# Half of the last chunk's masks added by VectorE, and the first chunk's work reordered, in a graph layer on one core

## The chip, the cores and the metric

The kernel runs on one core of a Trainium2 chip. The metric is the device time of one execution in microseconds. TensorE does the matrix products, VectorE and ScalarE the element-wise work, GpSimd (POOL in the profile) some of it and the issue of accumulating transfers, SyncE (SP) the issue of the plain ones.

## The reference

`x` is 4096 x 128, `adj` a sparse 4096 x 4096 matrix of positive numbers with a full diagonal.

```python
coefs = exp(-evals * max(t, 1e-8))[:, None]
x = layernorm(x + adj @ (coefs * (adj.T @ x)))          # spectral layer
Wh = x @ W
e = leaky_relu((Wh @ a[:128])[:, None] + (Wh @ a[128:])[None, :], 0.2)
e = where((adj > 0) | eye, e, -9e15)                    # attention layer
x = layernorm(x + softmax(e, axis=1) @ Wh)
```

## The kernel before

**Stage one** (to about 190 us) streams `adj` once and forms `adj.T @ x`. **Stage two** streams it again in eight groups (`GROUPS`) of 512 rows: TensorE transposes each 128 x 512 tile, multiplies it, and ScalarE and GpSimd make an int8 mask of it that goes to DRAM (`mask_dram`). The rows of a group are normalised, turned and projected while the next group runs.

**The attention stage** starts inside the last group of stage two. It works on four chunks (`CHUNKS`, `c` = 0 to 3) of 1024 destination rows, and in each on 32 tiles `t` of 128 source rows. A score tile is 128 x 1024 fp32 in SBUF. Two tiles are a pair `j`. The steps for one tile:

- `lift`: the score without mask goes into the score tile. VectorE does it in one instruction (line 1141). For the tiles in `POOL_TILES`, ScalarE first writes a bent score (`bend`, line 936) and GpSimd subtracts it from the shift (line 541).
- `add_mask` (line 548): when both tiles of a pair are lifted, GpSimd issues one accumulating transfer that adds the pair's int8 mask from DRAM to the 1 MB of scores in SBUF.
- `exponent` (line 926) on ScalarE, when the pair's transfer has landed.
- `attend` (line 764) on TensorE: four matmul instructions a tile, summed over the 32 tiles in two PSUM banks of 512 columns. Chunks 0 to 2 sum in banks 0 and 1 (tiles 24 to 31 of chunk 0 in 2 and 3), the last one in 2 and 3.

Score tiles are shared by the chunks, so `lift(c, t)` waits until TensorE has used tile `t` of chunk `c - 1`.

The **shift** of a chunk needs, for each destination row, the nearest unmasked source. For it every mask pair is read back once as a *pen* (256 KB, line 405, issued by SyncE into one of eight places, `pen_place`), and VectorE folds its two halves into a running minimum (`take_nearest`, lines 1193 to 1204; `take_both` folds a pair). `TASKS` is the order of the folds: those in `BACK_TASKS` happen in stage two at the steps of `FOLD_STEPS`, `FIRST_TASKS` in chunk 0, `LATE_TASKS` in chunks 1 and 2 at the tiles of `LATE_STEPS`; there the running minimum is in PSUM banks 2 and 3. When a chunk's folds are complete, TensorE turns the result (`turn_nearest`, line 705), VectorE reduces it (`find_least`, line 1147), TensorE spreads it (`spread_least`, line 714), and VectorE makes the shift (`make_shift`, lines 1155 and 1159) and a copy for GpSimd (`keep_shift`, line 1176). No tile of a chunk is lifted before its shift is there, with one exception: tiles 0 to 23 of chunk 0 use a first shift, and their sum is scaled later (ScalarE lines 992 and 998, VectorE `scale_first_sum`, line 1307) and joined to the other (`join_sums`, line 1262).

At the end of a chunk ScalarE copies the two banks out (`copy_attended`, line 972; for chunk 1 right after the chunk's last exponential, for chunk 2 after the third exponential of chunk 3). TensorE turns each 512-row block (line 637), VectorE divides by the sum, adds the rows of `x` and takes statistics in five steps (`finish_attention`, lines 1243 to 1105), ScalarE centres and scales in four pieces each (lines 868 and 876, at tiles 22, 23, 26 and 27 of the last chunk), and SyncE writes the output rows (line 455) and reads the next rows of `x` (line 451).

Every engine works through its own instructions in the order written, and waits on semaphores.

Of the kernel before, what the change touches and what calls it, by code (L numbers as in the profile page):

```python
# [35 lines left out]
def build(nc, x, adj, evals, t, W, a, out):  # L36
# [5 lines left out]
    ALU = mybir.AluOpType  # L42
# [30 lines left out]
    HAND_PAIRS = {0: (), 1: (), 2: (), 3: ()}  # L73

    def others(c, wanted):
# [6 lines left out]
        3: others(3, lambda t: t % 5 in (2, 4)),  # L82
# [9 lines left out]
    def chunk_tasks(c, pairs):  # L92
        return [(c, j) for j in pairs]

    THIRD = 8
# [5 lines left out]
        6: chunk_tasks(0, (8, 9)) + chunk_tasks(1, (8, 9)) + chunk_tasks(2, range(THIRD)) + chunk_tasks(0, (10, 11)),  # L101
        7: chunk_tasks(1, (10, 11)) + chunk_tasks(0, (12, 13)),
    }
    FIRST_TASKS = chunk_tasks(1, (12, 13)) + chunk_tasks(0, (14, 15)) + chunk_tasks(1, (14, 15))
    LATE_TASKS = {1: chunk_tasks(2, range(THIRD, PAIRS)) + chunk_tasks(3, range(4)), 2: chunk_tasks(3, range(4, PAIRS))}
# [7 lines left out]
        7: (6, 7, 8, 11, 27, 28, 29, 30),  # L113
    }
    LATE_STEPS = {1: (7, 8, 9, 11, 12, 13, 15, 16, 18, 20, 22, 24),
                  2: (0, 2, 4, 6, 8, 10, 12, 14, 16, 18, 20, 22)}
# [39 lines left out]
    HAND_PLACES = (5, 6)  # L156
# [18 lines left out]
    with ExitStack() as ctx:  # L175
# [175 lines left out]
        hand_masked = sem("hand_masked")  # L351
        left_attended = sem("left_attended")
# [9 lines left out]
        def _(sp):  # L362
# [32 lines left out]
            def load_pens(n):  # L395
# [7 lines left out]
                if n == IN_FIRST:  # L403
                    sp.wait_ge(factor_used, 1)
                sp.dma_start(pen_places[pen_place(n)], mask_dram[j, c, :, :, :]).then_inc(pens_in[pen_place(n)], 16)

            def load_hand(h):
                c, j = HANDS[h]
                if h < len(HAND_PLACES):
                    sp.wait_ge(nearest_turned, 2)  # L410
                else:
                    sp.wait_ge(hand_masked, 2 * (h - len(HAND_PLACES) + 1))
                sp.dma_start(pen_places[HAND_PLACES[h % 2]], mask_dram[j, c, :, :, :]).then_inc(hand_in[h % 2], 16)

# [42 lines left out]
            n = load_many_pens(max(IN_BACK + 2 - n, 0))  # L457
# [37 lines left out]
        def _(pool):  # L495
# [66 lines left out]
            for c in range(CHUNKS):  # L562
                masks_written(2 * c + 1)
                for j in range(len(EARLY_ADDS) if c == 0 else 0, PAIRS):
# [3 lines left out]
                    add_mask(c, j)  # L568
# [8 lines left out]
        def _(pe):  # L577
# [172 lines left out]
            def attend(c, t, sides=(0, 1)):  # L750
# [25 lines left out]
            for c in range(CHUNKS):  # L776
                for t in range(TILES):
# [4 lines left out]
                    if c == 0:  # L782
# [6 lines left out]
                        if t == 8:  # L789
                            pe.wait_ge(src_ready, GROUPS)  # L790
                            turn_nearest(0, 1)
                        if t == 10:
# [22 lines left out]
        def _(act):  # L815
# [107 lines left out]
            def exponent(c, t):  # L923

                act.wait_ge(mask_added[t // 2], 16 * (c + 1))
# [39 lines left out]
            def copy_attended(i):  # L965
# [5 lines left out]
                bank = (2 if i // 2 == JOINED else 0) + i % 2  # L971
# [3 lines left out]
            for c in range(CHUNKS):  # L975
                for t in range(len(EARLY_PROBS) if c == 0 else 0, TILES):
# [27 lines left out]
                    if c > 0:  # L1004
                        if t == 2 and c == JOINED:
# [20 lines left out]
        def _(dve):  # L1026
# [102 lines left out]
            def lift(c, t):  # L1129
# [5 lines left out]
                else:  # L1135
# [148 lines left out]
            lifts(18, 19)  # L1284
# [3 lines left out]
            take_both(n + 5)  # L1288
            n += len(FIRST_TASKS)
# [18 lines left out]

            for c in range(1, CHUNKS):
                finish = iter(())  # L1310
                for t in range(TILES):
                    if t not in POOL_TILES[c]:
                        lift(c, t)
                    if c == 1 and t == 2:
                        scale_first_sum()
                    if c == 1 and t == 6:
                        join_sums()
                    if t == 14 and c < JOINED:
# [3 lines left out]
                    if 14 <= t <= 18 or 20 <= t <= 24:  # L1322
# [4 lines left out]
                    if c + 1 < CHUNKS and t in (27, 28):  # L1327
                        find_least(c + 2, t - 27)
# [3 lines left out]
            for i in range(GROUPS - 4, GROUPS):  # L1332
# [24 lines left out]
```

## Time and profile before

| | |
|---|---|
| median of three runs | 811.49 us (809.36 to 813.34) |
| profiled execution | 812.62 us, span 810.9 us |
| TensorE busy | 755.3 us, 93% |
| VectorE busy | 645.9 us, 80% |
| ScalarE busy | 607.4 us, 75% |
| GpSimd busy | 414.4 us, 51% |
| accumulating transfers (64 pairs) | 67.11 MB, 30.4% of 16 DMA engines' span |
| TensorE clock, mean granted | 0.983 |

Busy shares are means over stages with different limits; the stage that matters here is the one from about 500 us on. Matmuls are pipelined and their ends modelled, so a busy TensorE is judged by the spacing of its instructions. Times are counted from the first instruction.

### The profile page before, as it was taken

The page shows a single profiled execution, that of the slowest core. Times are in us where ns is not written, and L with a number is a line of the kernel's source. Part 1 is how long each engine was busy: PE and PEld are TensorE (multiplying, and loading weights), DVE is VectorE, ACT ScalarE, POOL GpSimd, SP SyncE. Part 2 cuts the span into 40 slices and gives each one's busy share as a digit, 9 for nine tenths or more (in the row PEclk, how much of TensorE's full clock was granted, in tenths as well). Part 3 has the DMA queues.
Part 4 walks back from the last instruction along what each step waited for, and adds up shares of the span by engine and source line. Part 5 has one row for each costly group of instructions (what it writes and reads, how often), then busy time and mean ns, then how long its engine had stood idle before and what let it go on. Part 6 is the DMA issues. An engine that isn't in the chain of part 4 may idle for free.

```text
span 810.9 us, 10818 instructions
## 1 busy us (share of the span) xinstructions
PE 755.3 (93%) x3350; PEld 518.4 (64%) x3350; DVE 645.9 (80%) x878; ACT 607.4 (75%) x903; POOL 414.4 (51%) x296
## 2 busy tenths in 40 slices
PE   4999999999999999999999999989888598999994
PEld 3788888888888888778886665545333253454441
DVE  4999999998765676779899968888689988989702
ACT  5788888887877878667776657868676787888584
POOL 1000000004676766668777568811966779679900
PEclk9999999999999999999999999999999989999998
DMA  8999999996889898879989885994999999999992
GB/s 329 416 415 417 415 417 416 415 411 260 275 289 304 285 317 276 293 272 323 340 288 334 280 293 145 270 274 116 265 306 301 273 298 296 293 291 285 288 284 73
DMA packets 100228, 246.05 MB, mean 303 GB/s; under 512 B 5810, under 2 KB 59220, under 8 KB 83796
## 3 DMA queue, kind: packets, MB, share of 16 engines
q1 hardware_dynamic: 90624, 178.28, 61.0%
q0 software_dynamic: 9216, 67.11, 30.4%
q8 instruction: 22, 0.36, 0.2%
q14 instruction: 26, 0.21, 0.1%
q10 hardware_dynamic: 340, 0.08, 0.0%
HBM read 174.15 MB, written 20.97 MB: 241 GB/s over the span
## 4 chain that ended last, share of the span: by engine, by line
PE 54%; DMA 14%; DVE 10%; issue 9%; POOL 8%; ACT 3%; SPq 1%; DVEq 0%; ACTq 0%; POOLq 0%
PE ps L588 21%; PE ps L630 10%; PE ps L764 8%; PE ps L733 8%; DMA mask_dram<-mask 7%; POOL mask L518 5%; DMA late_rows<-mask_dram 4%; PE ps L624 4%; DVE ps L1200 3%; DMA turned_pens<-mask_dram 2%; DVE nearest L1193 1%; PE ps L714 1%; POOL late_rows L541 1%; POOL late_rows L548 1%; DMA work<-in_adj 1%
## 5 line engine op out<-in xcount | busy, mean ns | idle before, releaser
L518 POOL TENSOR_SCALAR mask<-adjT_high 128x512 int8<-128x512 f32 x104 | 171.2, 1649 | 259.7 <-ACT adjT_high L954 249.5
L1042 DVE TENSOR_TENSOR adjT_low<-ps,adjT_high 128x512 fp32r<-128x512 f32 x200 | 133.7, 685 | 54.4 <-ACT adjT_high L954 53.7
L1042 DVE TENSOR_TENSOR split_low<-work,split_high 128x1024 fp32r<-128x1024 f32 x128 | 156.2, 1225 | 17.7 <-ACT split_high L836 6.8
L836 ACT ACTIVATE split_high<-work 128x1024 fp32r<-128x1024 f32 x128 | 135.4, 1061 | 35.1 <-PE ps L588 27.4
L733 PEld LDWEIGHTS ps<-ident,work 128*128 128x128 f32 x1024 | 126.9, 141 | 49.8 <-issue 26.5
L954 ACT ACTIVATE adjT_high<-ps 128x512 fp32r<-128x512 f32 x200 | 117.2, 597 | 48.9 <-PE ps L733 44.8
L733 PE MATMUL ps<-ident,work 128*128 128x128 f32 x1024 | 153.5, 273 | 0.0
L764 PE MATMUL ps<-work,values 128*128 128x512 f32 x256 | 116.9, 609 | 7.5 <-ACT work L926 7.5
L764 PE MATMUL ps<-late_rows,values 128*128 128x512 f32 x256 | 114.7, 600 | 5.1 <-ACT late_rows L926 4.9
L588 PE MATMUL ps<-split_high,adjT_high 128*128 128x512 f32 x256 | 100.8, 394 | 10.9 <-DVE split_low L1042 10.9
L588 PE MATMUL ps<-split_high,adjT_low 128*128 128x512 f32 x256 | 100.3, 392 | 0.0
L588 PE MATMUL ps<-split_low,adjT_high 128*128 128x512 f32 x256 | 100.3, 392 | 0.0
L630 PE MATMUL ps<-adjT_high,split_high 128*128 128x512 f32 x200 | 95.5, 477 | 5.0 <-DVE adjT_low L1042 4.7
L764 PEld LDWEIGHTS ps<-work,values 128*128 128x128 f32 x256 | 48.5, 194 | 67.6 <-issue 53.8
L764 PEld LDWEIGHTS ps<-late_rows,values 128*128 128x128 f32 x256 | 47.7, 192 | 67.4 <-issue 51.9
L926 ACT ACTIVATE work<-work,bias_dst 128x1024 f32<-128x1024 f32 x64 | 70.8, 1143 | 23.8 <-DMA work<-mask_dram 23.8
L926 ACT ACTIVATE late_rows<-late_rows,bias_dst 128x1024 f32<-128x1024 f32 x64 | 70.6, 1137 | 23.9 <-DMA late_rows<-mask_dram 23.9
L630 PE MATMUL ps<-adjT_low,split_high 128*128 128x512 f32 x200 | 78.8, 394 | 0.0
L630 PE MATMUL ps<-adjT_high,split_low 128*128 128x512 f32 x200 | 78.0, 390 | 0.0
L541 POOL TENSOR_TENSOR late_rows<-base_rows,late_rows 128x1024 f32<-128x1024 f32 x25 | 71.4, 2936 | 0.1
L541 POOL TENSOR_TENSOR work<-base_rows,work 128x1024 f32<-128x1024 f32 x22 | 63.0, 2949 | 7.6 <-DVE base_rows L1176 7.6
L920 ACT ACTIVATE mask<-adjT_high 128x512 int8<-128x512 f32 x96 | 60.0, 625 | 7.5 <-DMA mask_dram<-mask 7.5
(112 smaller groups left out, 1163.3 us busy)
## 6 DMA issues: line engine op xcount, KB each, us to landing
work<-in_adj SPq DMA_DIRECT2D x64, 1024.0 KB, 11.3
work<-in_adj SPq DMA_DIRECT2D x32, 2048.0 KB, 9.4
work<-mask_dram POOLq DMA_DIRECT2D x32, 1024.0 KB, 10.3
late_rows<-mask_dram POOLq DMA_DIRECT2D x32, 1024.0 KB, 8.8
mask_dram<-mask SPq DMA_DIRECT2D x64, 256.0 KB, 8.6
turned_pens<-mask_dram SPq DMA_DIRECT2D x34, 256.0 KB, 4.3
pens<-mask_dram SPq DMA_DIRECT2D x30, 256.0 KB, 5.1
x_rows<-in_x SPq DMA_DIRECT2D x32, 64.0 KB, 8.4
```

Source lines behind the costliest of these rows:

```text
L518: nc.gpsimd.tensor_scalar(mask[:, batch % MASKS, first:first + GW], turned_part(g, k), 0.0, None, ALU.is_le).then_inc(masks_pool, 1)
L541: nc.gpsimd.tensor_tensor(halves(score_tile(t)), base_rows[:, c % 2, :, :], halves(score_tile(t)), ALU.subtract).then_inc(lifted_pool, 1)
L588: mm = nc.tensor.matmul(ps[:, 2 * q + b, :], xs[:, s, :], adjs[:, cols], start=(first and s == 0 and n == 0), stop=(last and s == SLOTS - ...
L624: nc.tensor.matmul(ps[:, 4 + g % 2, :], filtered[:, m, :], adjT_whole[:, m % 4, :], start=(m == 0), stop=(m == TILES - 1)).then_inc(adjT_u ...
L630: mm = nc.tensor.matmul(ps[:, 4 + g % 2, :], ys[:, m, :], adjs, start=(m == 0 and n == 0), stop=(m == TILES - 1 and n == 2))
L733: mm = nc.tensor.transpose(ps[:, k % 4, u * P:(u + 1) * P], work[:, s, c:c + P], ident[:, :])
L764: mm = nc.tensor.matmul(ps[:, bank + b, :], values[:, t, :], score_tile(t)[:, b * GW:(b + 1) * GW], start=(t in starts), stop=(t in stops))
L836: nc.scalar.activation(piece_parts(q)[0], work[:, s, q * PIECE:(q + 1) * PIECE], ACT.Copy)\
L920: nc.scalar.activation(mask[:, batch % MASKS, first:first + GW], turned_part(g, k), ACT.Relu, bias=1.0, scale=-1.0 / TINY).then_inc(masks_ ...
L926: nc.scalar.activation(score_tile(t), score_tile(t), ACT.Exp, bias=bias_dst[:, t:t + 1], scale=-SCALE)\
L954: nc.scalar.activation(part[:, k % 4, :], ps[:, k % 4, :], ACT.Copy)\
L1042: return nc.vector.tensor_tensor(low, whole, high.bitcast(fp32), ALU.subtract)
```

## The change

Eight of the last chunk's sixteen pairs (2, 4, 6, 8, 10, 12, 14, 15) get their mask from VectorE: it lifts a tile into PSUM banks 2 and 3, and a second instruction adds the int8 pen to it and writes the score tile. SyncE loads these pens into four places. GpSimd lifts 11 of the other 16 tiles. Since banks 2 and 3 are taken, the last chunk sums in banks 0 and 1. `copy_attended` of chunk 1 moves behind the third exponential of chunk 2. Two fold tasks move from the late chunks to stage two, the late pens rotate over six places instead of four, and in chunk 0 the lifts, folds and shifts come in another order. The scaling and joining of the first sum come some tiles later, and the first finish of the last chunk comes between its last tiles.

```diff
-    HAND_PAIRS = {0: (), 1: (), 2: (), 3: ()}
+    HAND_PAIRS = {0: (), 1: (), 2: (), 3: (2, 4, 6, 8, 10, 12, 14, 15)}
...
-        3: others(3, lambda t: t % 5 in (2, 4)),
+        3: others(3, lambda t: t % 2 == 1 or t % 8 == 6),
...
-    THIRD = 8
+    THIRD = 10
...
-        7: chunk_tasks(1, (10, 11)) + chunk_tasks(0, (12, 13)),
+        7: chunk_tasks(1, (10, 11)) + chunk_tasks(2, (8, 9)) + chunk_tasks(0, (12, 13)),
...
-        7: (6, 7, 8, 11, 27, 28, 29, 30),
+        7: (6, 7, 8, 11, 14, 17, 20, 23, 27, 28, 29, 30),
...
-    LATE_STEPS = {1: (7, 8, 9, 11, 12, 13, 15, 16, 18, 20, 22, 24),
-                  2: (0, 2, 4, 6, 8, 10, 12, 14, 16, 18, 20, 22)}
+    LATE_STEPS = {1: (9, 10, 11, 12, 13, 14, 15, 16, 18, 20, 22),
+                  2: (0, 2, 4, 6, 8, 10, 12, 14, 16, 18, 20)}
...
-        return (2, 3, 0, 1)[(n - IN_FIRST) % 4]
+        return (5, 6, 0, 1, 2, 3)[(n - IN_FIRST) % 6]
...
-    HAND_PLACES = (5, 6)
+    HAND_PLACES = (5, 6, 0, 1)
...
             def load_hand(h):
...
                 if h < len(HAND_PLACES):
                     sp.wait_ge(nearest_turned, 2)
+                    sp.wait_ge(nearest_taken, 2 * len(TASKS))
...
-            n = load_many_pens(max(IN_BACK + 2 - n, 0))
+            n = load_many_pens(max(IN_BACK + 4 - n, 0))
...
-                    add_mask(c, j)
+                    if j not in HAND_PAIRS[c]:
+                        add_mask(c, j)
...
-                bank = 2 if part == 1 or c == JOINED else 0
+                bank = 2 if part == 1 else 0
...
-                    if c == 2:
-                        pe.wait_ge(sumT_ready, GROUPS + 4)
+                    if c > 1:
+                        pe.wait_ge(sumT_ready, GROUPS + 2 * c)
...
-                        if t == 12:
+                        if t == (12 if c < JOINED else 20):
                             turn_attended(2 * c - 1)
...
+                if t // 2 in HAND_PAIRS[c]:
+                    act.wait_ge(hand_masked, 2 * HANDS.index((c, t // 2)) + t % 2 + 1)
...
-                        if t == 2 and c == JOINED:
+                        if t == 2 and c > 1:
                             copy_attended(2 * c - 2)
                             copy_attended(2 * c - 1)
...
-                if c == 1:
-                    copy_attended(2 * c)
-                    copy_attended(2 * c + 1)
...
+                by_hand = t // 2 in HAND_PAIRS[c]
+                if by_hand:
+                    dve.wait_ge(nearest_taken, 2 * len(TASKS))
+                    done = 2 * HANDS.index((c, t // 2)) + t % 2
+                    if done > 0:
+                        dve.wait_ge(hand_masked, done)
                 nc.vector.scalar_tensor_tensor(
-                    halves(score_tile(t)), halves(slope_src[:, c * CHUNK:(c + 1) * CHUNK]), slope_dst[:, t:t + 1],
+                    ps[:, 2:4, :] if by_hand else halves(score_tile(t)),
+                    halves(slope_src[:, c * CHUNK:(c + 1) * CHUNK]), slope_dst[:, t:t + 1],
                     first_shift if early else shift, ALU.min, ALU.add).then_inc(lifted_vector, 1)
...
-            lifts(18, 19)
+            lifts(18, 19, 20, 21)
             for b in range(2):
                 find_least(1, b)
             take_both(n + 4)
-            take_both(n + 5)
-            n += len(FIRST_TASKS)
...
             make_shift(0, 1)
-            lifts(20, 21)
+            take_both(n + 5)
+            n += len(FIRST_TASKS)
+            lifts(22, 23, 24, 25)
             for b in range(2):
                 find_least(2, b)
-            lifts(22, 23)
             keep_shift(0)
...
-            lifts(24, 25, 26, 28, 30)
+            lifts(26, 28, 30)
...
+            def add_pen(c, t):
+                h = HANDS.index((c, t // 2))
+                place = h % len(HAND_PLACES)
+                dve.wait_ge(hand_in[place], 16 * (h // len(HAND_PLACES) + 1))
+                dve.wait_ge(lifted_vector, lifts_by("vector", c, t))
+                nc.vector.scalar_tensor_tensor(halves(score_tile(t)), halves(pen_places[HAND_PLACES[place]][:, t % 2, :]),
+                                               1.0, ps[:, 2:4, :], ALU.mult, ALU.add).then_inc(hand_masked, 1)
...
+                    if t // 2 in HAND_PAIRS[c]:
+                        add_pen(c, t)
-                    if c == 1 and t == 2:
+                    if c == 1 and t == 6:
                         scale_first_sum()
-                    if c == 1 and t == 6:
+                    if c == 1 and t == 8:
                         join_sums()
-                    if t == 14 and c < JOINED:
+                    if t == (14 if c < JOINED else 28):
                         finish = finish_attention(2 * c - 2)
...
-                    if c + 1 < CHUNKS and t in (27, 28):
-                        find_least(c + 2, t - 27)
+                    if c + 1 < CHUNKS and t in (26, 27):
+                        find_least(c + 2, t - 26)
...
-            for i in range(GROUPS - 4, GROUPS):
+            for _ in finish:
+                pass
+            for i in range(GROUPS - 3, GROUPS):
```

## Rows read from the trace of the kernel before

**Rows 1.** Windows: stretch, busy time by engine, granted clock, DMA share, GB/s.

```profile
547.00:568.00 21.00, 21.00 (x80) 11.73 (x79) 16.96 (x19) 18.28 (x19) 2.96 (x4) 1.00 0.43 112
...
568.00:587.00 19.00, 16.09 (x37) 6.21 (x35) 12.74 (x13) 12.54 (x13) 17.71 (x12) 1.00 0.99 269
...
657.00:690.00 33.00, 30.79 (x72) 13.46 (x71) 28.39 (x25) 26.05 (x26) 30.60 (x18) 0.95 1.04 300
```

**Rows 2.** Timeline, TensorE: start, us, work, count, idle before and releaser.

```profile
676.15 12.27 PE L764 MATMUL ps<-work,values 128*128 128x512 f32 x24 [2.21 <-ACT work L926]
...
720.66 20.77 PE L764 MATMUL ps<-late_rows,values 128*128 128x512 f32 x48
741.26 10.46 PE L764 MATMUL ps<-work,values 128*128 128x512 f32 x24
...
793.60 5.60 PE L764 MATMUL ps<-late_rows,values 128*128 128x512 f32 x12 [1.22 <-ACT late_rows L926]
```

**Rows 3.** Windows, four microseconds after a wait of TensorE.

```profile
676.00:680.00 4.00, 3.85 (x6) 1.69 (x7) 3.87 (x4) 4.00 (x5) 4.00 (x3) 0.62 1.07 304
```

**Rows 4.** Timeline, ScalarE: exponentials, copies, a centring.

```profile
577.09 2.19 ACT L926 ACTIVATE late_rows<-late_rows,bias_dst 128x1024 f32<-128x1024 f32 x2 [1.18 <-DMA late_rows<-mask_dram]
...
691.55 2.19 ACT L926 ACTIVATE work<-work,bias_dst 128x1024 f32<-128x1024 f32 x2 [1.22 <-DMA work<-mask_dram]
...
700.34 2.19 ACT L926 ACTIVATE work<-work,bias_dst 128x1024 f32<-128x1024 f32 x2 [1.22 <-DMA work<-mask_dram]
...
740.11 1.15 ACT L926 ACTIVATE work<-work,bias_dst 128x1024 f32<-128x1024 f32 x1 [0.41 <-DMA work<-mask_dram]
741.46 0.60 ACT L972 ACTIVATE sumT<-ps 128x512 f32<-128x512 f32 x1 [0.21 <-PE ps L764]
...
743.77 2.19 ACT L926 ACTIVATE work<-work,bias_dst 128x1024 f32<-128x1024 f32 x2 [0.19 <-DMA work<-mask_dram]
...
777.23 1.15 ACT L926 ACTIVATE late_rows<-late_rows,bias_dst 128x1024 f32<-128x1024 f32 x1 [1.45 <-DMA late_rows<-mask_dram]
778.28 1.26 ACT L868 ACTIVATE x_rows<-x_rows,minus_mean 128x128 f32<-128x128 f32 x4
...
792.40 2.19 ACT L926 ACTIVATE late_rows<-late_rows,bias_dst 128x1024 f32<-128x1024 f32 x2 [1.20 <-DMA late_rows<-mask_dram]
```

**Rows 5.** DMA issues from 577 to 738 us: count, KB each, median us to landing.

```profile
turned_pens<-mask_dram SPq DMA_DIRECT2D x12, 256.0 KB, 7.6
pens<-mask_dram SPq DMA_DIRECT2D x12, 256.0 KB, 9.4
```

**Rows 6.** Timeline, VectorE: last group of stage two and chunk 0.

```profile
508.37 5.22 DVE L1141 SCALAR_TENSOR_TENSOR work<-slope_src,slope_dst,turned 128x1024 f32<-128x1024 f32 x4 [5.15 <-PE ps L733]
...
542.30 2.70 DVE L1193 SCALAR_TENSOR_TENSOR nearest<-turned_pens,minus_dst,nearest 128x1024 f32<-128x1024 int8 x2 [1.52 <-DMA turned_pens<-mask_dram]
...
562.65 1.29 DVE L1147 TENSOR_REDUCE least<-ps 128x4 f32<-128x512 f32 x2 [3.57 <-PE ps L705]
```

**Rows 7.** Timeline, GpSimd: the lift and the mask of pair 12.

```profile
567.62 2.37 POOL L541 TENSOR_TENSOR late_rows<-base_rows,late_rows 128x1024 f32<-128x1024 f32 x1
...
571.27 0.88 POOL L548 DMA_DIRECT2D late_rows<-mask_dram  x1 [1.29 <-DVE late_rows L1141]
```

**Rows 8.** Timeline, VectorE: scaling, folds, the last chunk's lifts, a finish.

```profile
587.95 3.85 DVE L1307 TENSOR_TENSOR turned<-turned 128x1024 f32<-128x1024 f32 x1 [7.10 <-ACT turned L998]
...
597.46 1.29 DVE L1195 TENSOR_SCALAR ps<-turned_pens,minus_dst 128x1024 f32<-128x1024 int8 x1 [1.23 <-DMA turned_pens<-mask_dram]
...
611.72 5.54 DVE L1200 SCALAR_TENSOR_TENSOR ps<-turned_pens,minus_dst,ps 128x1024 f32<-128x1024 int8 x4
...
724.78 12.00 DVE L1141 SCALAR_TENSOR_TENSOR work<-slope_src,slope_dst,ps 128x1024 f32<-128x1024 f32 x10
...
752.42 1.12 DVE L1249 SCALAR_TENSOR_TENSOR x_rows<-ps,one_over_sum,x_rows 128x127 f32<-128x127 f32 x4
```

**Rows 9.** Timeline, SyncE: the write of output rows ahead of the last chunk.

```profile
720.20 0.38 SPq L455 DMA_DIRECT2D out<-x_rows  x1
```

More of the change, by code:

```diff
@@ L100, in build @@
         5: chunk_tasks(1, (5,)) + chunk_tasks(0, (6, 7)) + chunk_tasks(1, (6, 7)),
-        6: chunk_tasks(0, (8, 9)) + chunk_tasks(1, (8, 9)) + chunk_tasks(2, range(THIRD)) + chunk_tasks(0, (10, 11)),
-        7: chunk_tasks(1, (10, 11)) + chunk_tasks(0, (12, 13)),
+        6: chunk_tasks(0, (8, 9)) + chunk_tasks(1, (8, 9)) + chunk_tasks(2, range(8)) + chunk_tasks(0, (10, 11)),
+        7: chunk_tasks(1, (10, 11)) + chunk_tasks(2, (8, 9)) + chunk_tasks(0, (12, 13)),
     }
     FIRST_TASKS = chunk_tasks(1, (12, 13)) + chunk_tasks(0, (14, 15)) + chunk_tasks(1, (14, 15))
-    LATE_TASKS = {1: chunk_tasks(2, range(THIRD, PAIRS)) + chunk_tasks(3, range(4)), 2: chunk_tasks(3, range(4, PAIRS))}
+    LATE_TASKS = {1: chunk_tasks(2, range(THIRD, PAIRS)) + chunk_tasks(3, range(5)), 2: chunk_tasks(3, range(5, PAIRS))}
     TASKS = [task for g in range(2, GROUPS) for task in BACK_TASKS[g]]         + FIRST_TASKS + LATE_TASKS[1] + LATE_TASKS[2]
@@ L351, in build @@
         hand_masked = sem("hand_masked")
+        hand_in = [sem(f"hand_in{i}") for i in range(len(HAND_PLACES))]
         left_attended = sem("left_attended")
@@ L402, in load_pens @@
                     sp.wait_ge(setup_done, 1)
-                if n == IN_FIRST:
+                elif pen_place(n) in (5, 6):
+                    sp.wait_ge(nearest_turned, 2)
+                if n == IN_FIRST + 4:
                     sp.wait_ge(factor_used, 1)
@@ L408, in load_hand @@
                 c, j = HANDS[h]
+                place = h % len(HAND_PLACES)
                 if h < len(HAND_PLACES):
                     sp.wait_ge(nearest_turned, 2)
+                    sp.wait_ge(nearest_taken, 2 * len(TASKS))
                 else:
                     sp.wait_ge(hand_masked, 2 * (h - len(HAND_PLACES) + 1))
-                sp.dma_start(pen_places[HAND_PLACES[h % 2]], mask_dram[j, c, :, :, :]).then_inc(hand_in[h % 2], 16)
+                sp.dma_start(pen_places[HAND_PLACES[place]], mask_dram[j, c, :, :, :]).then_inc(hand_in[place], 16)
             def load_x(g):
@@ L788, in _ @@
                             project_src(GROUPS - 1)
-                        if t == 8:
+                        if t == 9:
                             pe.wait_ge(src_ready, GROUPS)
                             turn_nearest(0, 1)
-                        if t == 10:
+                        if t == 12:
                             spread_least(1)
@@ L923, in exponent @@
             def exponent(c, t):
-                act.wait_ge(mask_added[t // 2], 16 * (c + 1))
+                if t // 2 in HAND_PAIRS[c]:
+                    act.wait_ge(hand_masked, 2 * HANDS.index((c, t // 2)) + t % 2 + 1)
+                else:
+                    act.wait_ge(mask_added[t // 2], 16 * sum(t // 2 not in HAND_PAIRS[b] for b in range(c + 1)))
                 nc.scalar.activation(score_tile(t), score_tile(t), ACT.Exp, bias=bias_dst[:, t:t + 1], scale=-SCALE)\
@@ L970, in copy_attended @@
                 act.wait_ge(rows_psum, GROUPS + i - 1)
-                bank = (2 if i // 2 == JOINED else 0) + i % 2
+                bank = i % 2
                 nc.scalar.activation(sum_of(i), ps[:, bank, :], ACT.Copy).then_inc(sumT_ready, 1)
@@ L1321, in _ @@
                         finish = finish_attention(2 * c - 1)
-                    if 14 <= t <= 18 or 20 <= t <= 24:
+                    if t in (14, 15, 16, 17, 18, 20, 21, 22, 23, 24) and c < JOINED or t >= 28 and c == JOINED:
                         next(finish, None)
```

1 line of the change is left out of this document (added).

## The prediction

> **What bounds the kernel now.** I read the windows view first, by stages. From 568 us on the DMA engines are full [rows 1]; between 547 and 568 us their share is 0.43, and only there is room. Then TensorE's own timeline [rows 2]: twelve value tiles take 20.77 us when nothing is missing, 1.73 us each, and the last chunk's 32 tiles run from 741.26 to 799.20 us with a single wait of 1.22 us ahead of the last piece. So two things end together: the accumulating transfers that add the masks, and TensorE. Third, the exponentials on ScalarE, whose waits show when a pair landed [rows 4]. From 743.77 to 777.23 us nine pairs land, 3.72 us each, with nothing beside them; where one 256 KB pen goes with each pair (691.55 to 700.34 us, two pairs) it is 4.40, so a pen costs the transfers 0.69 us. Last, VectorE and GpSimd around the changed places [rows 6 to 8].
>
> The profiled execution took 812.62 us for a span of 810.9, and is 1.1 us above the median of the three runs, 811.49. I sum against 812.62 and give the forecast against the median. Less than 0.5% (4.1 us) either way can't be told from no change.
>
> **The change, part by part.**
>
> *Two more folds in stage two.* Four instructions of about 1.3 us at steps 14, 17, 20 and 23 of the last group. VectorE stood still for 5.15 us before 508.37 us, waiting for a transpose [rows 6]; three of the four (3.9 us) lie in that. The fourth moves the lifts of tiles 10 and 11 by 1.3 us, ahead of masks that GpSimd issues later anyway. Cost nothing; without that cover 5 us.
>
> *First chunk reordered.* The pen places are dealt anew: three pens now queue behind the last mask writes where two did. The second of them ended VectorE's wait at 542.30 us [rows 6]; a third one, one pair's spacing later, lands at about 546.0 and is folded by 548.7, where the first chunk's nearest was complete at 545.0 before. From 545.0 to the shift kept for GpSimd (567.5, where GpSimd's lift at 567.62 could start, rows 7) passed 22.5 us, 3.57 of them a wait for TensorE [rows 6]. That wait goes, but two lifts (2.4 us) now come ahead: 18.9 + 2.4 = 21.3, so 570.0. GpSimd's lift of 2.37 us then lets pair 12's mask go at 572.5 instead of 571.27 [rows 7]: the full stretch of the transfers starts 1.2 us later (0 to 3).
>
> *Scaling the partial sums later.* VectorE stood 7.10 us before the scaling and 1.23 us before the first fold [rows 8]. Two more lifts now fill the first, early pens remove the second, and each late chunk has one task fewer (two folds of 1.42 us: four take 5.54 us, rows 8). VectorE gains some 5 us ahead of chunk two. But from 577.09 us on the transfers are full, so this gives them nothing to move sooner.
>
> *The transfers up to pair 1 of the last chunk.* Its landing was at 740.11 us, pair 12 of the first chunk at 577.09 [rows 4]: 163.0 us for 37 pairs and 33 small ones (24 pens, rows 5, and by the code five reads of x1 rows and four writes of output). 37 x 3.72 + 33 x 0.69 = 160.4; 2.6 us were idle. After the change four of the pens come in the idle stretch ahead of 568, two in stage two, and about three of the hand pens are new: 30 small ones, 2.1 us less. The folds that now stand close together (steps 9 to 16 of chunk one) hold back some lifts and so some masks: 0.5 us more idle time (0 to 3). Together +1.2 - 2.1 + 0.5 = -0.4: pair 1 at 739.7.
>
> *Banks and copies.* The hand lifts need PSUM banks 2 and 3, so the last chunk sums in banks 0 and 1 like the one before, and TensorE may not start it until ScalarE has copied those out. ScalarE does that after its third exponential, which needs pair 1. That exponential and the two copies took from 740.11 to 742.5 [rows 4], so TensorE starts at 739.7 + 2.4 = 742.1, not 741.26. It will have finished chunk two about six microseconds earlier (an estimate: the wait of 2.21 us at 676.15 [rows 2] becomes the copies' 1.1, the folds that the turning of the nearest waits for are 2.8 shorter, and 1 to 3 us of lost clock go) and stand idle until then: what the earlier stages gain ends here. After a wait of 2.21 us its first 24 pieces took 12.27 us, against 10.46 without one [rows 2], and the granted clock from 676 to 680 us was 0.62 [rows 3], so most of that time at the lower of its two levels, 1.2 instead of 2.4 GHz: 1.8 us lost (0 to 3.6).
>
> *Eight pairs by VectorE.* Eight accumulating transfers, 8 x 3.72 = 29.8 us, leave the queues of the last chunk. But TensorE's 57.9 us less its 1.22 us wait are 56.7 us of work whatever the masks do. So this part gives 1.2 us at most. End of TensorE: 742.1 + 56.7 + 1.8 = 800.6, 1.4 us later than 799.20; the tail behind it is the same. 812.62 + 1.4 = 814.0; against the median 811.49 + 1.4 = 812.9.
>
> It must stay hidden. A hand tile is a lift into PSUM and an add out of it, each waiting for the other. No row has the pair; the nearest are folds with PSUM in and out, 1.42 us apart when chained [rows 8], so 2.84 a tile; from below two unchained lifts (ten take 12.00 us, rows 8), 2.4; from above an operation that GpSimd may hold, the scaling's 3.85 us [rows 8], 7.7. I take 2.84, the nearest. VectorE would start the chunk at about 720 (724.78 less one task of 2.8 us and some 2 us): 16 x 2.84 + 5 x 1.20 + 3 (the five steps of one block's finish, the longest of them 1.12, rows 8) = 54.4. The first hand pen is issued behind the write of output rows, 720.20 before [rows 9], now about 718; pens took 7.6 to 9.4 us [rows 5], so it lands near 727, 3 us after it is wanted. VectorE is done at about 777.5. ScalarE centres that block after tile 22 (778.28 before, rows 4) and now has to wait until then: nine exponentials of 1.04 and four steps of 1.2 stand behind the wait, 14.2 us, 791.7. TensorE ended 4.6 us after the last exponential [rows 2, 4]: 796.3, before 800.6. The slack is 4.3 us.
>
> The Trainium skill ("SBUF — State Buffer", Who interferes with whom) has VectorE's second SBUF input go through a read port shared with GpSimd, held for the whole instruction; one SBUF input doesn't collide. The scaling has two and took 3.85; the hand operations have one, so by that rule they cost 45 us in all, by the scaling's row 123. It lowers the chance of the slower rival below.
>
> The Trainium skill ("DMA: Bandwidth & Descriptors", Queues, rings and completion order) lets each DMA engine change between queues packet by packet. By it a pen would land a few microseconds after its issue whatever pairs are queued, and the hand chain would end 3 us sooner, with 7 us of slack; the rows' 7.6 to 9.4 us say otherwise.
>
> **Rivals.**
> *Slower: the hand chain sets the end.* For it: VectorE has no gap in 54 us, ScalarE's wait at tile 22 puts 14.2 us behind its end, the slack is only 4.3 us. Against it: 1.42 us is measured on the same forms. It decides from 3.1 us a tile; at 3.6 (both operations half a microsecond longer for the pen or the partner) it costs 16 x 0.5 = 8 us, 821.
> *Faster: the transfers close up.* If no idle time is left (2.6 + 0.5), the third pen doesn't come late (1.2) and the clock isn't lost (1.8), TensorE starts at 737.8 and ends at 794.5, but then the hand chain at 796.3 is the end: 2.9 us faster, 808.6; with the hand chain shorter too, 806.
> *The relief counts after all.* If the last chunk were bound by the transfers alone, some 22 us of 29.8 would come back, and 795 be near. TensorE's unbroken rows speak against it.
>
> **How the numbers follow.** Forecast (small loss or none) 0.52, hand chain 0.25, transfers closing up 0.19, full relief 0.04. Each spreads over the bounds: of the forecast nearly all lies within 4.1 us; of the hand chain some 0.2 beyond; of the closing up 0.1 beyond. Faster 0.15, same 0.58, slower 0.27. The range 807.5 to 818.5 leaves out the full relief and the worse half of the hand chain.
>
> **What would show it.** Right: TensorE idle some 6 us ahead of the last chunk, ended by ScalarE's copies; the last chunk's TensorE stretch as long as before; ScalarE waiting about 10 us at the first centring of the last chunk; VectorE busy to about 777 us; pairs 3.7 to 4.4 us apart through chunk two. Wrong: a start of the last chunk far from 742 us, or TensorE waiting for exponentials in it.

## The result and the profile after

The changed kernel takes 829.23 us (median of three, 823.23 to 829.85) against 811.49: 1.0202 times as long, 95% interval 1.0137 to 1.0267. It is slower, and outside the predicted range of 807.5 to 818.5. The profiled execution took 823.23 us for a span of 821.4; it is the fastest of four, so its rows show less of the loss than a usual run.

The last chunk came out as predicted, only later. TensorE's timeline of the changed kernel, which answers to [rows 2] (start, us, work, count, idle before and releaser):

```profile
545.34 2.05 PE L661 MATMUL ps<-sumT,src_weights 128*128 128x512 f32 x2 [9.57 <-DVE bias_dst L1133]
...
750.66 12.97 PE L770 MATMUL ps<-work,values 128*128 128x512 f32 x24 [6.13 <-ACT turned L981]
...
790.10 19.05 PE L770 MATMUL ps<-late_rows,values 128*128 128x512 f32 x44
```

The 9.57 us in the first row are a wait of VectorE for a pen, seen from TensorE: it waits for copies that VectorE makes behind that fold (more below). TensorE stands 6.13 us ahead of the last chunk, for ScalarE's copies, and then works 58.5 us without a wait, 750.66 to 809.15. Its granted clock after that wait was 0.50 in the first four microseconds, as the window says (stretch, busy times, clock, DMA share, GB/s):

```profile
750.60:754.60 4.00, 3.94 (x5) 1.85 (x6) 3.64 (x4) 4.00 (x5) 3.48 (x4) 0.50 1.01 298
```

ScalarE's timeline of the changed kernel, for [rows 4]:

```profile
748.39 1.15 ACT L935 ACTIVATE work<-work,bias_dst 128x1024 f32<-128x1024 f32 x1 [2.19 <-DMA work<-mask_dram]
749.45 0.58 ACT L981 ACTIVATE sumT<-ps 128x512 f32<-128x512 f32 x1
...
783.82 1.28 ACT L874 ACTIVATE x_rows<-x_rows,minus_mean 128x128 f32<-128x128 f32 x4 [11.20 <-DVE var L1111]
```

Pair 1 of the last chunk landed at 748.4, not 739.7. These 8.7 us are nearly the whole miss of this execution (823.23 for 814.0), and they were lost much earlier. VectorE's timeline of the changed kernel, for [rows 6] and [rows 8]:

```profile
527.98 2.48 DVE L1153 SCALAR_TENSOR_TENSOR late_rows<-slope_src,slope_dst,turned 128x1024 f32<-128x1024 f32 x2
542.22 2.70 DVE L1206 SCALAR_TENSOR_TENSOR nearest<-turned_pens,minus_dst,nearest 128x1024 f32<-128x1024 int8 x2 [11.76 <-DMA turned_pens<-mask_dram]
...
571.77 1.22 DVE L1189 TENSOR_TENSOR base_rows<-ps,slope_src 128x1024 f32<-128x1024 f32 x1
...
590.72 11.69 DVE L1319 TENSOR_TENSOR turned<-turned 128x1024 f32<-128x1024 f32 x1 [4.36 <-ACT turned L1007]
...
736.40 1.22 DVE L1326 SCALAR_TENSOR_TENSOR work<-nearest_pens,ps 128x1024 f32<-128x1024 int8 x1 [5.76 <-DMA nearest_pens<-mask_dram]
737.76 1.29 DVE L1153 SCALAR_TENSOR_TENSOR ps<-slope_src,slope_dst,ps 128x1024 f32<-128x1024 f32 x1
```

Two rows are new. VectorE waits 11.76 us for a pen where it waited 1.05 (the row below, of the kernel before) and 1.52, and the scaling takes 11.69 us instead of 3.85.

```profile
538.08 2.70 DVE L1193 SCALAR_TENSOR_TENSOR nearest<-turned_pens,minus_dst,nearest 128x1024 f32<-128x1024 int8 x2 [1.05 <-DMA turned_pens<-mask_dram]
```

The pens' landing is in the view of DMA issues from 521.85 to 524 us (count, KB each, median us from issue to landing), of the changed kernel:

```profile
work<-mask_dram POOLq DMA_DIRECT2D x2, 1024.0 KB, 9.3
pens<-mask_dram SPq DMA_DIRECT2D x2, 256.0 KB, 19.8
mask_dram<-mask SPq DMA_DIRECT2D x1, 256.0 KB, 18.7
turned_pens<-mask_dram SPq DMA_DIRECT2D x1, 256.0 KB, 19.7
```

and of the kernel before, 524.75 to 526 us:

```profile
turned_pens<-mask_dram SPq DMA_DIRECT2D x2, 256.0 KB, 15.0
mask_dram<-mask SPq DMA_DIRECT2D x1, 256.0 KB, 11.0
```

By the code the last mask write is made of 512-byte pieces. The three pens stand behind it in SyncE's queue. It took 18.7 us instead of 11.0 and landed as GpSimd's pairs ran dry: from 541 to 543 us GpSimd's queue moved 3 packets. Before, the pairs paused sooner: from 534 to 536 us GpSimd's queue moved 48 packets and SyncE's 350.

### The profile page after: what moved, and what is told of

It is laid out like the page before. It is cut to its first block and busy times, and to the rows that moved or that the text cites. A ratio compares the mean times of both kernels' runs of the same rounds, so it can differ in the third digit from the quotient of the medians.

```text
span 821.4 us, 10862 instructions
## 1 busy us (share of the span) xinstructions
PE 758.2 (92%) x3350; PEld 519.1 (63%) x3350; DVE 665.7 (81%) x895; ACT 606.1 (74%) x902; POOL 406.9 (50%) x287
## 5 line engine op out<-in xcount | busy, mean ns | idle before, releaser
L523 POOL TENSOR_SCALAR mask<-adjT_high 128x512 int8<-128x512 f32 x104 | 173.0, 1666 | 255.8 <-ACT adjT_high L963 246.5
L770 PE MATMUL ps<-work,values 128*128 128x512 f32 x256 | 121.5, 630 | 15.7 <-ACT turned L981 12.2
L770 PEld LDWEIGHTS ps<-work,values 128*128 128x128 f32 x256 | 50.6, 204 | 79.7 <-issue 71.3
L1206 DVE SCALAR_TENSOR_TENSOR nearest<-turned_pens,minus_dst,nearest 128x1024 f32<-128x1024 int8 x48 | 64.1, 1336 | 13.9 <-DMA turned_pens<-mask_dram 11.8
L546 POOL TENSOR_TENSOR late_rows<-base_rows,late_rows 128x1024 f32<-128x1024 f32 x23 | 62.5, 2733 | 3.7 <-DVE base_rows L1189 3.7
```

Of the source, the lines that this page charges most:

```text
L523: nc.gpsimd.tensor_scalar(mask[:, batch % MASKS, first:first + GW], turned_part(g, k), 0.0, None, ALU.is_le).then_inc(masks_pool, 1)
L546: nc.gpsimd.tensor_tensor(halves(score_tile(t)), base_rows[:, c % 2, :, :], halves(score_tile(t)), ALU.subtract).then_inc(lifted_pool, 1)
L770: mm = nc.tensor.matmul(ps[:, bank + b, :], values[:, t, :], score_tile(t)[:, b * GW:(b + 1) * GW], start=(t in starts), stop=(t in stops))
L1206: taken = nc.vector.scalar_tensor_tensor(rows, pen, here, rows, ALU.add, ALU.min)
```

## The experiments

Theory A, after the result: the loss lies ahead of the last chunk, in pens that land late behind transfers of small pieces while GpSimd's pairs are queued, and in the scaling, held by GpSimd. Rivals: one of the two alone; the last chunk's part (VectorE's pairs, the copies). From the fifth run on the expectations call it theory C that the loss lies ahead of the last chunk. Times are medians; the ratio is to the kernel before in the same set, with its 95% interval. Two times of the trace show where a loss arises: the landing of pair 12 of the first chunk (577.1 before, 581.2 after) and the time from there to pair 1 of the last chunk (163.0 before, 167.1 after).

**The changed kernel again.** No edit.

> The changed kernel again, unaltered, as the base of this set. In its first trace the scaling of the first sum took 11.69 us (3.85 before) while GpSimd lifted tile after tile beside it, and VectorE waited 11.76 us for a pen of the first chunk (1.05 and 1.52 before). Theory A (the loss comes from these two, which start the later transfers late): both recur, 11 to 13 us each, since the number of GpSimd's lifts and the queue of SyncE are the same each time; time 823 to 830. Rival B (the loss comes from the last chunk alone, its banks, copies and pens; the two are chance): they differ much from run to run, and the time with them not at all.

826.78 us, 1.0197 (1.0127 to 1.0266): the loss repeats. Pair 12 at 583.5, 166.9 to pair 1.

**Scaling early.**

```diff
-                    if c == 1 and t == 6:
+                    if c == 1 and t == 2:
                         scale_first_sum()
-                    if c == 1 and t == 8:
+                    if c == 1 and t == 6:
                         join_sums()
```

> The scaling and the joining of the sums go back to tiles 2 and 6 of chunk one, the rest stays changed. Theory A: GpSimd soon waits for VectorE's lift of tile 4, which stands behind the scaling, so its lifts stop and the scaling ends in 3.5 to 4.5 us instead of 11.7; joining about 7 us earlier; pair 1 of the last chunk lands 3 to 6 us earlier, and the time falls by as much, to about 822 to 825 against 829. Rival B: the scaling may get shorter, but the last chunk starts when it did, within 1 us, and the time stays.

824.74 us, 1.0165 (1.0098 to 1.0232). The scaling takes 3.92 us, and the time from pair 12 to pair 1 falls from 166.9 to 161.2. So the transfers get nearly six microseconds back, but the time is only 2 us below the changed kernel's, with intervals that overlap: the last chunk loses them again. VectorE's timeline of this run:

```profile
742.52 1.22 DVE L1326 SCALAR_TENSOR_TENSOR work<-nearest_pens,ps 128x1024 f32<-128x1024 int8 x1 [16.66 <-DMA nearest_pens<-mask_dram]
```

The hand pens landed some 20 us after their issue, and TensorE took 66.2 us for the last chunk.

**Scaling out of PSUM.** ScalarE's two copies of the first sum are left out, and TensorE starts chunk one behind the scaling instead of behind them.

```diff
-                            for b in range(2):
-                                kept = nc.scalar.activation(first_sum[:, b, :], ps[:, b, :], ACT.Copy)
...
-                nc.vector.tensor_tensor(first_sum, first_sum, first_shift, ALU.mult)
+                nc.vector.tensor_tensor(first_sum, ps[:, 0:2, :], first_shift, ALU.mult)
```

> The scaling stays at tile 6, but VectorE reads the first sum straight from its PSUM banks instead of from ScalarE's copy in SBUF (the copy is left out), so only one of its inputs is in SBUF. Theory A: 1.2 to 1.3 us instead of 11.7, beside the same GpSimd lifts; it also no longer waits 4.4 us for the copy; VectorE reaches the joining early and waits there for TensorE; time 3 to 7 us less than the changed kernel, 822 to 826. Had the length nothing to do with the second SBUF input, it would stay near 11. Rival B: the scaling gets short, the time stays.

829.45 us, 1.0228 (1.0142 to 1.0314): the scaling got short as theory A says, but the 3 to 7 us less did not come. VectorE's timeline of this run:

```profile
590.17 1.22 DVE L1316 TENSOR_TENSOR turned<-ps,turned 128x1024 f32<-128x1024 f32 x1
...
624.17 2.71 DVE L1209 SCALAR_TENSOR_TENSOR ps<-turned_pens,minus_dst,ps 128x1024 f32<-128x1024 int8 x2 [8.12 <-DMA turned_pens<-mask_dram]
```

With one SBUF input the same multiplication takes 1.22 us instead of 11.69, while GpSimd lifts tile after tile in both. GpSimd's timeline of the changed kernel shows what stood beside the long one:

```profile
588.31 3.34 POOL L546 TENSOR_TENSOR work<-base_rows,work 128x1024 f32<-128x1024 f32 x1
...
591.23 3.64 POOL L546 TENSOR_TENSOR work<-base_rows,work 128x1024 f32<-128x1024 f32 x1
...
594.15 3.95 POOL L546 TENSOR_TENSOR work<-base_rows,work 128x1024 f32<-128x1024 f32 x1
...
597.07 4.26 POOL L546 TENSOR_TENSOR work<-base_rows,work 128x1024 f32<-128x1024 f32 x1
603.91 0.88 POOL L553 DMA_DIRECT2D work<-mask_dram  x1 [2.58 <-DVE work L1153]
```

The scaling starts in the first of these four lifts and ends 1.1 us after the last (602.41 and 601.33). Before, GpSimd stopped sooner, as it needed the lift of tile 4 that VectorE had not made yet. GpSimd's timeline of the kernel before:

```profile
587.03 3.68 POOL L541 TENSOR_TENSOR work<-base_rows,work 128x1024 f32<-128x1024 f32 x1
593.29 0.88 POOL L548 DMA_DIRECT2D work<-mask_dram  x1 [2.58 <-DVE work L1141]
```

There the scaling (587.95 to 591.80) ended 1.1 us after this one lift (590.71), and the early scaling of the run above (591.70 to 595.62) 1.1 us after its one (594.53). The Trainium skill ("SBUF — State Buffer", Who interferes with whom) says that a VectorE instruction with two SBUF inputs contends with GpSimd's reads and one with a single SBUF input doesn't; 11.69 and 1.22 us agree. But freeing it gave the kernel nothing: VectorE then waited 8.12 us for a pen. That GpSimd's pairs, queued sooner, held it up is argued here; it stood behind a read of x rows that landed 19.7 us after its issue.

**The two folds back in the late chunks.**

```diff
-    THIRD = 10
+    THIRD = 8
...
-        7: chunk_tasks(1, (10, 11)) + chunk_tasks(2, (8, 9)) + chunk_tasks(0, (12, 13)),
+        7: chunk_tasks(1, (10, 11)) + chunk_tasks(0, (12, 13)),
```

with `FOLD_STEPS`, `LATE_TASKS` and one late step in each chunk to match.

> The two fold tasks taken into stage two go back to the late chunks (24 late tasks instead of 22), and with them the pens of the first chunk get their old places: two instead of three behind the last mask writes. Theory A: VectorE's wait for the first of them falls from 11.8 to 1 to 4 us, the first lift of chunk one comes 4 to 7 us earlier, but two tasks of 2.8 us come back behind it; time 0 to 5 us less than the changed kernel. Rival B: time the same or 3 us more, from the tasks that came back.

816.81 us, 1.0058 (1.0028 to 1.0087): ten microseconds below the changed kernel, where theory A had 0 to 5. The wait for a pen falls from 11.0 to 0.7 us, and pair 12 lands at 570.2 instead of 583.5. So the folds in stage two cost through their pens: by `pens_wanted` they push the pens of pairs 12 and 13 of the second chunk from the second step of the last group to the third and fourth, the latter behind the last mask write. That pen is the one VectorE wants first: it waits from 530.46 on instead of 537.03, and till 542.22 instead of 538.08. The scaling is still long (11.45 us), and from pair 12 to pair 1 it takes 169.4 us.

**The last chunk's part alone on the kernel before.** `HAND_PAIRS`, banks, copies ahead of the last chunk and first finish as changed, all else as before.

> The kernel before with the last chunk's part alone: eight pairs by VectorE, sums in banks 0 and 1, copies ahead of the last chunk, four hand places, first finish from tile 28; everything up to chunk two stays as before. Theory C (the loss of the change lies in the first chunk's pens and in chunk one's folds and scaling): pair 1 of the last chunk lands within 2 us of 740.1, TensorE starts the last chunk at about 743 and ends it about 58.5 later, 801 to 803: 1.001 to 1.006 times before. Rival (the last chunk's part is the loss: hand pens that land late, VectorE as the bound): TensorE stands in the last chunk for exponentials, 66 us for its 32 tiles as in the run with the early scaling, 1.010 to 1.015.

818.30 us, 1.0069 (1.0031 to 1.0107). Between the two expectations. VectorE waited 15.5 us for the first hand pen in the profiled execution, which took 825.68 us; its wait at the median is not known.

**The first part alone.** `HAND_PAIRS[3] = ()`, the last chunk's lifts and banks as before, all else as changed.

> The changed kernel without the last chunk's part: all sixteen pairs by transfers, sums in banks 2 and 3 again; folds, first chunk's order, pen places and the later scaling as changed. Theory C: pair 1 of the last chunk lands 6 to 9 us later than before, at 746 to 749, TensorE starts the last chunk right then and is held to the transfers, 1.007 to 1.013 times before. Rival (the last chunk's part is the loss): 0.997 to 1.003.

819.91 us, 1.0139 (1.0080 to 1.0199), pair 12 at 583.2: a little above theory C's range (to 1.013), and far from the rival's. The two parts alone add to 1.021, the change's own ratio; two thirds of it is the first part.

**Pens ahead of the last mask write**, in the changed kernel.

```diff
-                    if g == GROUPS - 1:
+                    if g == GROUPS - 1 and s < SLOTS - 1:
                         write_mask(g, s)
                     while n < pens_wanted(n, g, s):
                         load_pens(n)
                         n += 1
+                    if g == GROUPS - 1 and s == SLOTS - 1:
+                        write_mask(g, s)
```

> The changed kernel with SyncE's three pens of the last step of stage two ahead of the last mask write in its order. If the pens stood behind that write alone, they land by 533, VectorE's wait of 11.8 us goes, the shift kept for GpSimd comes at 570 to 573, the mask write comes later and holds GpSimd's pairs of group 7 up by a few us; 1.005 to 1.012 times before. If any plain transfer has to wait while GpSimd's pairs are queued, the pens land at 538 to 542 as before the edit, and the time is that of the changed kernel within 0.3%.

818.36 us, 1.0084 (1.0047 to 1.0122). The DMA issues of this run from 520 to 523 us:

```profile
pens<-mask_dram SPq DMA_DIRECT2D x2, 256.0 KB, 5.1
turned_pens<-mask_dram SPq DMA_DIRECT2D x1, 256.0 KB, 5.4
```

Five microseconds instead of twenty, VectorE's wait gone, pair 12 at 573.4 instead of 583.5. TensorE ends chunk two at 734.7 us (741.4 before); but VectorE stands 17.27 us for the first hand pen, and TensorE takes 66.4 us for the last chunk.

**Folds back and scaling early together**, the second and fourth edits.

> The changed kernel with the two folds back in the late chunks and the scaling and joining back at tiles 2 and 6 of chunk one. Theory C: the two gains add: shift for GpSimd at 568 to 571, scaling about 3.9 us, pair 1 of the last chunk at 733 to 736, TensorE starts that chunk near 738 and, if the hand pens are there in time, ends at 796 to 797: 0.993 to 0.997 times before. If the hand pens land 20 us after their issue as in the run with the early scaling, the gain of the earlier stages is given back in the last chunk: 1.000 to 1.010.

814.01 us, 1.0033 (1.0001 to 1.0066): pair 12 at 573.0, but 167.0 us from there to pair 1, since the transfers of chunk two took 72.9 us, with 17 small ones landing among its pairs (67.0 us and 11 in the mended first part below). The gains did not add, and neither expectation had that reason.

**First four hand pens early**, on the run with the pens first: SyncE issues them behind `load_x1(4)`, at tile 26 of chunk two, ahead of `write_rows(3)`.

> The run with the pens ahead of the mask write, and in SyncE's order the first four hand pens right behind the read of x rows of tile 26 in chunk two, ahead of the write of output rows that they stood behind. If those pens are what holds the last chunk (VectorE stood 17.3 us for the first of them, and TensorE took 66.4 us for the chunk): they are issued at about 705, land by 720, VectorE's wait goes, TensorE starts at about 740 and takes 58 to 59 us: 0.997 to 1.002 times before. If VectorE's pair of operations or the copies hold it: no change against 1.008.

815.40 us, 1.0036 (1.0008 to 1.0065). The wait moves to the fifth hand pen (VectorE, this run):

```profile
754.21 1.22 DVE L1331 SCALAR_TENSOR_TENSOR late_rows<-nearest_pens,ps 128x1024 f32<-128x1024 int8 x1 [10.70 <-DMA nearest_pens<-mask_dram]
```

**The first part alone, mended**: pens ahead of the mask write, scaling at tile 2, all pairs by transfers.

> The first part alone (all sixteen pairs of the last chunk by transfers), with the pens ahead of the last mask write and the scaling back at tile 2 of chunk one. If late pens and the scaling are the whole loss of this part (1.014 times before as changed), chunk two ends on TensorE at 730 to 733 and the last chunk, held to the transfers, 64 to 65 us later: 0.993 to 0.998 times before. If something else in the order of the first chunk costs time: 1.000 or more.

803.92 us, 0.9892 (0.9856 to 0.9928), pair 12 at 571.0, 160.8 to pair 1: faster than both kernels, and below the expected range. Late pens and the long scaling were the whole loss of this part and hid a gain of one per cent.

**All mended**, the last chunk's part too, with the copies behind the first exponential.

> The changed kernel with all the mends: pens ahead of the last mask write, scaling at tile 2, the four hand pens early, and ScalarE's copies of chunk two behind the first exponential of the last chunk instead of the third. Theory C: chunk two ends on TensorE at 730 to 733, the last chunk starts 4 us later and takes 58 to 59 us: 0.989 to 0.995 times before. If the part of the last chunk costs more than it gives even with its pens there: not below the run of the first part alone with the same mends.

811.11 us, 0.9991 (0.9959 to 1.0023). The last chunk's part still costs one per cent against the run before. The view of DMA queues and issues from 722 to 749 us of this run (packets, MB, share of 16 engines; then the issues):

```profile
q0 software_dynamic: 956, 7.02, 94.4%
q1 hardware_dynamic: 960, 0.61, 9.9%
...
nearest_pens<-mask_dram SPq DMA_DIRECT2D x1, 256.0 KB, 25.7
```

and the issues from 712 to 740 us:

```profile
nearest_pens<-mask_dram SPq DMA_DIRECT2D x2, 256.0 KB, 28.2
pens<-mask_dram SPq DMA_DIRECT2D x2, 256.0 KB, 17.4
out<-x_rows SPq DMA_DIRECT2D x1, 256.0 KB, 22.1
turned<-x_dram SPq DMA_DIRECT2D x1, 256.0 KB, 36.3
```

This is the mechanism. GpSimd's queue (q0) and SyncE's (q1) moved the same number of packets, 956 and 960, but q0's held 7.3 KB each and q1's 0.64. A row of x or of the output is 128 fp32, 512 bytes, so 256 KB of them are 512 packets. At 956 packets in 27 us these take 14.5 us; the read of x rows, issued 0.4 us behind the write, landed 14.6 us after it. A pen (by the code 2 KB a partition) is 128 packets, 3.6 us, and pens in a row came one with each pair. The Trainium skill ("DMA: Bandwidth & Descriptors", Queues, rings and completion order) has each DMA engine go round the queues packet by packet; the equal counts agree. In the changed kernel it was the same for the last mask write. The view of DMA queues from 529 to 531 us:

```profile
q0 software_dynamic: 65, 0.53, 96.3%
q1 hardware_dynamic: 66, 0.03, 8.5%
```

**The last chunk's part alone, hand pens early.**

> The last chunk's part alone on the kernel before, with the four hand pens early. If only their late landing made that part slow (1.007 alone, with a wait of 15.5 us on VectorE): they land by 728, TensorE starts the last chunk at 743 to 745 and takes 58 to 59 us, 0.999 to 1.004 times before. If the part is slow for another reason: 1.005 to 1.010 as without the mend.

819.11 us, 1.0071 (1.0043 to 1.0099), no better: the fifth hand pen made VectorE wait 8.9 us. Pair 12 landed at 581.2, four microseconds later than in the trace of before, in code that is the same up to there. Stage two ended 1.9 us later (TensorE's first turn behind it at 525.65 against 523.73), and VectorE waited 5.26 us for TensorE's turn of the second chunk's nearest where it waited 3.57: TensorE's granted clock was 0.63 in the four microseconds from 547.2, after a wait of its own, and 1.00 in the four from 545 before. So some of this ratio may arise ahead of the last chunk; one trace of each can't tell.

**All mended, and the rows late**: `write_rows(3)` and `load_x1(5)` behind the last hand pen.

> The run with all the mends, and SyncE's write of output rows and read of x rows at the start of the last chunk moved behind the last hand pen. If those two transfers of 512-byte pieces are what held the fifth hand pen (issued 720.7, landed 751.5; VectorE stood 10.9 us): it lands within 10 us of its issue, VectorE's wait goes, TensorE's last chunk takes 58 to 59 us instead of 61.4, 0.994 to 0.997 times before. If any plain transfer is held while pairs are queued: the pens land as late as in that run, and the time stays at 0.999. By either the run of the first part alone with its mends (0.989) stays faster, since pair 1 of the last chunk cannot land sooner with three hand pens more ahead of it.

804.14 us, 0.9907 (0.9877 to 0.9936), below the expected 0.994 to 0.997. The DMA issues of this run from 720 to 742 us, and TensorE's timeline:

```profile
nearest_pens<-mask_dram SPq DMA_DIRECT2D x2, 256.0 KB, 8.7
pens<-mask_dram SPq DMA_DIRECT2D x2, 256.0 KB, 9.3
```

```profile
735.16 10.54 PE L774 MATMUL ps<-work,values 128*128 128x512 f32 x24 [1.50 <-ACT turned L985]
...
772.16 19.05 PE L774 MATMUL ps<-late_rows,values 128*128 128x512 f32 x44
```

The hand pens land in nine microseconds, no wait for them is left, and the last chunk takes 56.0 us. Its part now costs nothing, and gives nothing either.

**The first part alone with the pens first, scaling late.**

> The first part alone with the pens ahead of the last mask write, the scaling still at tile 6 of chunk one. It splits the gain of the mended first part (from 1.014 to 0.989): if the pens' 8 to 10 us at the shift of chunk one reach the end and the scaling's 8 us are half hidden, 0.995 to 0.999 times before; if the scaling is worth nothing, 0.989 as with both; if the pens are worth nothing, 1.010 or more.

808.64 us, 0.9954 (0.9933 to 0.9974), by the first expectation. The pens' place is worth 1.0139 to 0.9954, about 15 us; the scaling the rest, 0.9954 to 0.989, about 5 us. Its trace is of an execution of 814.49 us, 6 us above the median, and has a wait of VectorE of 13.96 us for a pen in chunk two, where the mended run above has 1.06: which pens come late is not the same in every execution.

**The same with the scaling out of PSUM.**

> The first part alone with the pens ahead of the last mask write, VectorE scaling the first sum out of PSUM (ScalarE's two copies left out), the scaling at tile 6. If the scaling's length is all that matters (about 1.2 us instead of 4.0): 0.986 to 0.990 times before. If GpSimd, no longer held, queues its pairs ahead of a pen that VectorE wants (a wait of 8 us in chunk one, as in the earlier run with the scaling out of PSUM): 0.993 to 1.000.

811.11 us, 0.9994 (0.9970 to 1.0017): the second expectation. VectorE's timeline of this run:

```profile
611.64 2.71 DVE L1211 SCALAR_TENSOR_TENSOR ps<-turned_pens,minus_dst,ps 128x1024 f32<-128x1024 int8 x2 [7.81 <-DMA turned_pens<-mask_dram]
```

**The mended first part again.**

> The first part alone with both mends once more, beside the others on the same chip: 0.986 to 0.993 times before by its first interval.

803.21 us, 0.9888 (0.9846 to 0.9929). TensorE's timeline of this run:

```profile
729.20 3.70 PE L772 MATMUL ps<-work,values 128*128 128x512 f32 x8 [0.25 <-ACT work L937]
...
785.22 5.60 PE L772 MATMUL ps<-late_rows,values 128*128 128x512 f32 x12 [1.25 <-ACT late_rows L937]
```

Without VectorE's pairs the last chunk takes 61.6 us, held to the transfers, but starts six microseconds sooner than with them (735.16): no hand pens went ahead of its first pairs, and there are no copies to wait for. The two runs end the same, 803.2 and 804.1.

## Why the prediction was wrong

- *Two more folds in stage two, cost nothing.* This step failed, and with the scaling below it is the loss of the stages ahead. The instructions lie hidden as said, but their pens push another one, which VectorE wants first, behind the last mask write: a wait of 11 us, gone when the folds go back or the pens go first.
- *First chunk reordered, +1.2 (0 to 3).* The pens were seen to queue behind the mask writes, and priced at one more pair's spacing. They landed 19.7 us after issue, where two had taken 15.0. The shift for GpSimd's lift came at 573.0 instead of 570.0, in a run whose stage two ended 3.7 us sooner than the profiled one of before; pair 12 landed at 581.2 instead of 578.3.
- *Scaling later, VectorE gains 5 us, the transfers nothing.* Wrong in both halves; this step failed too. The scaling grew from 3.85 to 11.69 us, because at its new place GpSimd no longer waits for a lift that stands behind it. Through late lifts it took the transfers 5.7 us (166.9 against 161.2).
- *The transfers up to pair 1.* 161.4 us were forecast from pair 12 on, 167.1 it took. By the same terms (37 x 3.72 + 30 x 0.69 = 158.3) the idle time was 8.8 us instead of 3.1; from 592 to 671 us the DMA share was 0.95, where it was 1.02 from 589.4 to 665.2 before. Together 2.9 + 5.7 = 8.6 us, and pair 1 at 748.4 instead of 739.7.
- *Banks and copies.* The copies were right: 2.3 us from pair 1 to TensorE's start for 2.4. The idle time, 6.13 us for about 6, is in part luck: TensorE did not end chunk two some six microseconds earlier than before but at 744.53, three later (741.43), and pair 1 was late as well.
- *Last chunk on TensorE, 58.5 us.* 58.5 measured, by two small misses that cancel: the first 24 pieces took 12.97 us, so 2.5 were lost to the clock and not 1.8, and the rest makes 56.0 and not 56.7. ScalarE's stall was 11.2 us for about 10.
- *The hand chain.* 2.76 us a tile (737.76 less 736.40 and the next 1.40) against 2.84; the first hand pen was waited for 5.76 us, not 3. The rival of a long hand chain, which was to bring 821, did not decide: its pair of operations was as short as forecast. Late hand pens did, in the runs with the scaling early and with the pens first (16.66 and 17.27 us of wait), four times the forecast slack of 4.3 us; the two runs with the folds back had no such wait.
- *The rule on queues.* The prediction read it as a landing within a few microseconds, against the rows. Counted in packets it says the opposite, and 956 to 960 agree: a transfer of 512-byte pieces takes as long as some four pairs, and whatever SyncE issued behind it waits.

The end of TensorE's last chunk came 8.5 us later than forecast (809.15 for 800.6), which with the forecast's 814.0 gives 822.5 of this execution's 823.23. That the median lies 6 us above it is not explained by these rows. In the repeated run's trace (825.44) the waits were about as long, and stage two ended 3.2 us later (523.22 against 520.04).

## What to carry to other kernels

In a stretch where one queue is full of transfers with large packets, look at what else shares the DMA engines by its number of packets, not its bytes, and order a queue so that nothing urgent stands behind small pieces. An edit that only moves work within one engine can change which transfers are queued when, so list the loads that it moves past. And a two-input SBUF operation of VectorE is to be placed where GpSimd is about to wait.

## What was not expected of the hardware

- 256 KB in 512-byte pieces took 2.4 us where nothing was queued (the output rows at 778 us in the run with all mends) and 14.6 us beside queued pairs (the read of x rows in that run, from the landing of the write ahead of it).
- A multiplication of 1.22 us lasted 11.69 us beside back-to-back lifts on GpSimd: it was held through four of them, not for one.
- Earlier masks were no sure gain: in three runs where GpSimd could issue sooner (the two with the scaling out of PSUM, the pens first in the changed kernel) VectorE waited 7.8 to 17.3 us for a later pen. In the mended first part it did not.
